# Routing in batches of two groups, with a shorter choice of the two experts, its VectorE operations spread between the large ones, and the scatters begun three steps sooner

## The chip, the cores and the metric

The kernel runs on one core of one Trainium2 chip. The metric is the device time of one execution in microseconds. An execution has one span, from the first to the last instruction; there is no exchange with other cores.

## The reference

The input x holds 128 graphs of 128 nodes with 128 features. Four blocks follow each other, each with a layer norm before it and a residual around it:

```
x = x + gnn0(layernorm(x), adj)      # attention with one head, elu
x = x + ffn0(layernorm(x))           # 8 experts 128->256->128, relu, the top 2 of 8 by gate logits
x = x + gnn1(layernorm(x), adj)      # attention with four heads of 32, elu
x = x + ffn1(layernorm(x))           # 8 experts, gelu, the top 2 of 8 by softmax probability
```

The gate gives each of the 16,384 nodes eight logits. In layer 0 the weights of the two chosen experts are a softmax over the two logits alone; in layer 1 they are the two values of the softmax over all eight. Both are the exponentials of the logits less the largest one, divided by a sum: of two exponentials in layer 0, of eight in layer 1.

## The kernel before, in words

All of x lies in SBUF (`X`, one row of 133 numbers for each node: 128 features, mean and inverse deviation, the two expert weights, and the node's number). A layer `l` has two stages.

**Attention stage.** It goes over 32 groups of four graphs in steps `t`. A step is a pipeline: each engine has its own program, written out in order, and in step t it works on several groups at different depths. VectorE (`step`, L1054) takes row maxima of the scores of group t-2, the leaky part, the moments of group t and of group t-5 (the second norm), the elu of group t-4 and the gate logits of group t-7. GpSimd (L439 to L455) works out the inverse deviations (L397, L399), normalises the group (L405, L408) and then issues the scatters. In layer 1 a step has four units `u`, one for each graph of a group, and everything of the second half of the pipeline runs one step later (`later`).

**Routing inside the attention stage, before.** A batch is four groups, 16 graphs (`RQ = 4`, `RG = 16`). When their logits are all in `lg`, VectorE's `choose` (L992) finds the largest and the second largest logit of each node, the lower index winning a tie. It does so in four pieces, one at the end of each of four steps (in layer 1 in unit 2). The pieces are chains: a helper, `link`, has VectorE wait for each operation's result right behind it. Each piece thus has 6 to 8 operations one after the other, 27 in all. The result is a one-hot over the 28 pairs of experts (`pc`, L1017) and two weights per node, written into `X`. TensorE's `ranks` (L620) then counts, with one matmul by a triangular matrix and 16 by a matrix of ones (L630, L632), how many nodes of each pair stand before each node, and VectorE's `place` (L1039, five operations) makes row numbers of it in `idx_rows` and moves on the bases. `ranks` writes the same PSUM bank (`G_`) as the gate logits. So `ranks` waits until the logits before it are taken (`lg_done`), and the next `logits` on TensorE waits for `slots_done`, which `place` sets with its last operation.

**Scatters.** GpSimd waits for `slots_done` and issues one indirect DMA for each graph (L453), four in each step, from step 15 on in layer 0 and from step 16 on in layer 1. They write every row of `X` into the region of its pair in DRAM (`rows_by_pair`). There are 128 for each layer. Steps in which GpSimd has nothing else to do hold only scatters.

**Between the stages.** When the last batch is placed, VectorE makes a plan of tiles (21 links), and SyncE and ScalarE write 28 blocks of empty rows behind the 28 regions (`zero_ends`, L290). SyncE starts to load tiles only when all 128 scatters and all 28 blocks have landed.

**Expert stage.** It goes over 155 tiles of 128 rows, each row of a tile belonging to the same pair of experts: load, normalise, transpose, 8 matmuls up (L687), activation, 8 matmuls down (L700), weighting, and an indirect DMA back (L475). Nothing in it is changed.

Of the kernel before, what the change touches and what calls it, by code (L numbers as in the profile page):

```python
# [30 lines left out]
ALU = mybir.AluOpType  # L31
ACT = mybir.ActivationFunctionType
AX_X = mybir.AxisListType.X

P = 128
QG = 4
TQ = 8
RQ = 4
NE = 8
# [13 lines left out]
def build_program(nc, x, adj, gnn_w, gnn_a, gate_w, gate_b, w1, b1, w2, b2, consts, out):  # L53
# [4 lines left out]
    RG = QG * RQ  # L58
# [6 lines left out]
    ROUTE_LINKS, PLACE_LINKS, PLAN_LINKS, PACK_LINKS = 24, 3, 21, 8  # L65
# [7 lines left out]
    with ExitStack() as ctx:  # L73
# [26 lines left out]
        def two(name, shape, dt=F32):  # L100
# [32 lines left out]
        lg = sb("lg", [P, RG, NE])  # L133
        m1 = sb("m1", [P, RG])
        lm = sb("lm", [P, RG, NE])
        EX = sb("EX", [P, RG, NE])
        eq = sb("eq", [P, RG, NE])
        c1 = sb("c1", [P, RG])
        oh = sb("oh", [P, RG, NE])
        lgb = sb("lgb", [P, RG, NE])  # L140
        l2 = sb("l2", [P, RG, NE])
        sel = sb("sel", [P, RG, NE])
        tmp8 = sb("tmp8", [P, RG, NE])
        code = sb("code", [P, RG])
        den = sb("den", [P, RG])
        cw = sb("cw", [P, RG, NE])
        cwh = sb("cwh", [P, RG, NE])
# [5 lines left out]
        cst = sb("cst", [P, 3 * NE + 5 * NPAIR])  # L153
        revidx, pow2, pow2x2 = (cst[:, k * NE:(k + 1) * NE] for k in range(3))
        pairconst, region, grow_region, grow_lower, grow_upper = (
            cst[:, 3 * NE + k * NPAIR:3 * NE + (k + 1) * NPAIR] for k in range(5))
# [5 lines left out]
        wpair = sb("wpair", [P, RG, 2])  # L162
# [42 lines left out]
        route, lm_done, EX_done, pc_done = sem("route"), sem("lm_done"), sem("EX_done"), sem("pc_done")  # L205
# [68 lines left out]
        def of_batch(t, b):  # L274
            if isinstance(b, int):
                return t[:, RG * b:RG * b + RG]
            return t[:, bass.ds(b * RG, RG)]
# [81 lines left out]
        def _(pool):  # L359
# [77 lines left out]
            for l in range(2):  # L437
                for t in range(NQ + 15 + l):
# [43 lines left out]
        def _(pe):  # L482
# [14 lines left out]
            for l in range(2):  # L497
# [110 lines left out]
                def logits(t, j, B):  # L608
# [5 lines left out]
                    if j == 3 - l and not (isinstance(t, int) and B < 3):  # L614
                        pe.wait_ge(slots_done, l * NB + B - 2)
# [6 lines left out]
                def ranks(t, j, B):  # L622

                    if j != 2 or not there(t, 14, NQ):
                        return
                    width = (RG + 1) * NPAIR
                    pe.wait_ge(pc_done, l * NB + B - 2)

                    pe.wait_ge(lg_done, l * NQ + (min(t - 6, NQ) if isinstance(t, int) else t - 6))
# [6 lines left out]
                def step(t, j, B):  # L636
                    if l == 0:
                        turn(t, j, 0)
                        transposes(t, j)
                        logits(t, j, B)  # L640
# [3 lines left out]
                        ranks(t, j, B)  # L644
                        transposes2(t, j)
                    else:
                        late = later(l, t, j, B)
                        for u in range(4):
# [3 lines left out]
                            if u == 0:  # L652
                                transposes2(*late[0:2])
                                ranks(*late)
# [6 lines left out]
                            else:  # L661
                                scores(t, j, u)
                                logits(*late)
# [4 lines left out]
                attention_steps(pe, step, 11 + l)  # L668
# [39 lines left out]
        def _(act):  # L708
# [9 lines left out]
            for l in range(2):  # L718
# [76 lines left out]
                def exp_logits(t, j, B):  # L795
                    if j == 3 and there(t, 11, NQ):
                        act.wait_ge(lm_done, l * NB + B - 1)
                        act.activation(EX[:, :, :], lm[:, :, :], ACT.Exp).then_inc(EX_done, 1)

                def step(t, j, B):  # L800
                    if l == 0:
# [9 lines left out]
                        exp_logits(t, j, B)  # L811
                    else:
                        late = later(l, t, j, B)
                        for u in range(4):
# [10 lines left out]
                            else:  # L825
                                copy_sums(t, j)
                                copy_h(t, j)
                                exp_logits(*late)

                attention_steps(act, step, 8 + l)  # L830
# [32 lines left out]
        def _(dve):  # L863
# [22 lines left out]
            for l in range(2):  # L886
# [98 lines left out]
                def first_of(link, values, peak, onehot):  # L985

                    link(dve.tensor_tensor(eq[:, :, :], values, each(peak, NE), ALU.is_equal))
                    link(dve.tensor_tensor(eq[:, :, :], eq[:, :, :], along(revidx, RG), ALU.mult))
                    link(dve.tensor_reduce(c1[:, :], eq[:, :, :], AX_X, ALU.max))
                    link(dve.tensor_tensor(onehot, eq[:, :, :], each(c1[:, :], NE), ALU.is_equal))  # L990

                def choose(t, j, B):  # L992


                    V = dve
# [214 lines left out]
```

## Time and profile before

| | |
|---|---|
| median of three runs | 1728.83 us (1726.56 to 1733.02) |
| the profiled execution's own time | 1734.63 us |
| its span | 1732.8 us |
| mean granted TensorE clock | 0.883 |
| PE busy | 1444.4 us, 83% |
| VectorE (DVE) busy | 1188.2 us, 69% |
| ScalarE (ACT) busy | 1211.5 us, 70% |
| GpSimd (POOL) busy | 1032.9 us, 60% |

The shares are averages over stages that differ. In the page's 40 slices the two expert stages show up as PE at 9 to 10 tenths, roughly from 430 to 790 us and from 1370 us to the end; the attention stages are what lies before each, and ahead of each expert stage is a stretch in which PE is nearly idle while the DMA engines have their highest share. Times of rows are microseconds from the start of the span. "L453" is line 453 of the kernel.

### The profile page before, as it was taken

To read this page: it belongs to the slowest core of one execution; us is meant where nothing else is said; L and a number is where in the kernel's file an instruction comes from. 1 tells how busy PE (TensorE), PEld (TensorE's weight loads), DVE (VectorE), ACT (ScalarE), POOL (GpSimd) and SP (SyncE) were. 2 spreads that over 40 slices of the span, in tenths; PEclk is the share of its full clock that TensorE was granted. 3 is DMA by queue.
4 is the path that set the end of the run, shared out by engine and by line. 5 is a ranking of instruction groups with operands and counts; after the bars stand their busy time and mean duration, and the time that the engine had idled before them with its cause. 6 is when DMAs were issued, how large, how long until landed. Compare 5 with 4: busy or idle time off the path is not lost. (4 is left out here: it accounts for less than half of the span.)

```text
span 1732.8 us, 37822 instructions
## 1 busy us (share of the span) xinstructions
PE 1444.4 (83%) x10678; PEld 1266.3 (73%) x10728; DVE 1188.2 (69%) x3675; ACT 1211.5 (70%) x3964; POOL 1032.9 (60%) x1226
## 2 busy tenths in 40 slices
PE   5887777631999999996899989899962499999998
PEld 4776666520888888985788778778751488988887
DVE  3787777762566666663788999999975266666665
ACT  3876666610788888883998888878840388888886
POOL 4648878776444444445465587787766444444444
PEclk9988888755999999996998888889965699999999
DMA  7100000032121222116200000000004112222221
GB/s 209 45 1 25 26 25 24 31 77 56 50 59 53 61 57 59 56 47 177 68 2 2 2 20 20 19 19 17 24 24 89 48 53 56 57 58 57 58 61 28
DMA packets 118316, 83.04 MB, mean 48 GB/s; under 512 B 23549, under 2 KB 109841, under 8 KB 118108
## 3 DMA queue, kind: packets, MB, share of 16 engines
q1 hardware_dynamic: 95964, 44.43, 10.3%
q0 software_dynamic: 18112, 34.27, 6.1%
q10 hardware_dynamic: 4032, 1.91, 0.7%
q8 instruction: 88, 1.44, 0.4%
q14 instruction: 120, 0.98, 0.2%
HBM read 42.43 MB, written 41.63 MB: 49 GB/s over the span
## 5 line engine op out<-in xcount | busy, mean ns | idle before, releaser
L854 ACT ACTIVATE hh<-bank,weights 128x128 f32<-128x128 f32 x1240 | 353.6, 368 | 134.9 <-PE bank L687 134.9
L700 PE MATMUL bank<-weights,hh 128*128 128x128 f32 x2480 | 360.7, 289 | 0.0
L687 PE MATMUL bank<-xsT,weights 128*128 128x128 f32 x2480 | 331.6, 278 | 0.0
L700 PEld LDWEIGHTS bank<-weights,hh 128*128 128x128 f32 x2480 | 301.5, 192 | 37.4 <-issue 0.4
L453 POOL DMA_INDIRECT rows_by_pair<-X,idx_rows x256 | 261.8, 1023 | 85.8 <-issue 84.9
L687 PEld LDWEIGHTS bank<-xsT,weights 128*128 128x128 f32 x2480 | 305.5, 194 | 0.0
L475 POOL DMA_INDIRECT out_dram<-yo,xs x155 | 167.8, 1082 | 200.6 <-DVE yo L1162 176.6
L475 POOL DMA_INDIRECT between_blocks<-yo,xs x155 | 170.4, 1099 | 186.2 <-DVE yo L1162 176.6
L846 ACT ACTIVATE weights<-experts 128x578 f32 x310 | 217.2, 701 | 53.2 <-issue 53.2
L757 ACT ACTIVATE ps<-es,negm 128x128 f32<-128x128 f32 x640 | 248.9, 404 | 0.1
L1149 DVE TENSOR_SCALAR xsn<-xs 128x128 f32<-128x128 f32 x310 | 113.1, 365 | 190.4 <-issue 158.4
L1159 DVE SCALAR_TENSOR_TENSOR ya<-bank,xs 128x128 f32<-128x128 f32 x310 | 108.8, 351 | 143.6 <-PE bank L700 142.0
L594 PE MATMUL bank<-hsb,pT 128*128 128x32 f32 (+1 forms) x1280 | 188.0, 296 | 0.3 <-ACT pT L767 0.3
L594 PEld LDWEIGHTS bank<-hsb,pT 128*128 128x128 f32 x1280 | 177.2, 214 | 0.6 <-issue 0.6
L680 PE MATMUL bank<-ident,xsn 128*128 128x128 f32 x310 | 85.9, 277 | 87.0 <-DVE xsn L1149 87.0
L1151 DVE COPY weights<-experts 128x578 f32 x310 | 142.9, 461 | 0.5
L749 ACT ACTIVATE rel<-bank 128x512 f32<-128x512 f32 x160 | 96.4, 603 | 59.8 <-DVE nmx L915 59.7
L849 ACT ACTIVATE xsT<-bank 128x128 f32<-128x128 f32 x310 | 90.5, 292 | 64.0 <-PE bank L680 64.0
L915 DVE TENSOR_REDUCE nmx<-bank 128x4 f32<-128x512 f32 x160 | 108.5, 678 | 36.7 <-PE bank L555 19.6
L575 PE MATMUL bank<-ident,ps 128*128 128x128 f32 x640 | 110.1, 299 | 26.7 <-ACT ps L757 19.3
L757 ACT ACTIVATION_READ_ACCUMULATOR ps<-es,negm 128x1 f32 x640 | 130.3, 204 | 0.0
L399 POOL TENSOR_TENSOR mv<-mv,neghalf 128x8 f32<-128x8 f32 (+1 forms) x75 | 117.5, 1566 | 6.3
(159 smaller groups left out, 2712.6 us busy)
## 6 DMA issues: line engine op xcount, KB each, us to landing
xs<-rows_by_pair SPq DMA_DIRECT2D x310, 66.5 KB
X<-in_x_dram SPq DMA_DIRECT2D x32, 256.0 KB, 4.1
X<-between_blocks SPq DMA_DIRECT2D x32, 256.0 KB, 4.0
experts<-in_L_ffn_W_dram SPq DMA_DIRECT2D x32, 128.0 KB, 2.4
rows_by_pair<-X,idx_rows POOLq DMA_INDIRECT x256, 2.4
between_blocks<-yo,xs POOLq DMA_INDIRECT x155
out_dram<-yo,xs POOLq DMA_INDIRECT x155
rows_by_pair<-no_row SPq DMA_DIRECT2D x29, 66.5 KB
```

Of the source, the lines that this page charges most:

```text
L399: pool.tensor_tensor(var, var, neghalf[:, 0:(hi - lo) * QG], ALU.pow).then_inc(rstd, 1)
L453: pool.indirect_dma_start(rows_dram, bass.IndirectOffsetOnAxis(ap=idx_rows[l][:, n:n + 1], axis=0), X[:, n, :], None).then_inc(scattered, 16)
L475: pool.indirect_dma_start(result, bass.IndirectOffsetOnAxis(ap=xs[j][:, ROW - 1:ROW].bitcast(U32), axis=0), yo[j % 4][:, :], None, bounds_ ...
L575: mm = pe.transpose(PT_[:, i * P:(i + 1) * P], ps[k][:, i * P:(i + 1) * P], ident[:, :])
L594: mm = pe.matmul(O_[ph % 2][:, c], p_i, hsb[ph][:, c], start=True, stop=True)
L687: mm = pe.matmul(HH_[k][:, c * P:(c + 1) * P], wst[k][:, c // 2, (c % 2) * P:(c % 2 + 1) * P], xsT[k % 2][:, :], start=True, stop=True)
L700: mm = pe.matmul(y, hh[k % 2][:, 2 * e + c, :], wst[k][:, e, SECOND + c * P:SECOND + (c + 1) * P], start=False, stop=(e == c == 1))
L757: ins = act.activation(ps[k][:, i * P:(i + 1) * P], es[k][:, i * P:(i + 1) * P], ACT.Exp, bias=negm[ph if l == 0 else u][:, i:i + 1], accu ...
L846: act.activation(wst[j % 4][:, 1, :], experts[:, bass.ds(expert, 1), :].rearrange("p a c -> p (a c)"), ACT.Copy).then_inc(staged_upper, 1)
L854: ins = act.activation(hh[k % 2][:, c, :], HH_[k][:, c * P:(c + 1) * P], func, bias=wst[k][:, c // 2, HID + c % 2:HID + c % 2 + 1])
L1149: dve.tensor_scalar(xsn[j % 4][:, :], xs[j][:, 0:P], xs[j][:, P:P + 1], xs[j][:, P + 1:P + 2], ALU.subtract, ALU.mult).then_inc(xsn_done, 1)
L1151: dve.tensor_copy(wst[j % 4][:, 0, :], experts[:, bass.ds(expert, 1), :].rearrange("p a c -> p (a c)")).then_inc(staged, 1)
```

## The change

The batch becomes two groups, 8 graphs (`BQ = 2`, `RG = 8`), so there are 16 batches in a layer. Each operation of the routing works on half the columns and is issued twice as often. `lg` holds two batches.

The choice of experts becomes `first` (7 operations, in step t for the batch with t - 9 = 2b), `second` (7, one step later) and `weights` (4, two steps later), 18 in all, and `place` has five as before, in the step of `weights`. The table entries are powers of two that fall with the expert's index, so a maximum of `eq * rev2` finds the lower index of a tie, and the code of a pair is the sum `c1 + c2` of two such maxima; which of the two weights belongs to the lower expert comes from comparing `c1` and `c2`. The exponential is taken of nine columns: the eight differences to the largest logit, and the second largest difference.

None of the operations is followed at once by a wait for itself. Each waits, before it starts, for the one ahead of it in its chain, and between the two, as a rule, the step has one of VectorE's large operations. In layer 0, `first(4)`, `first(5)` and `first(6)` follow each other at the end of a step; in layer 1 `first(2)` and `first(3)` stand side by side.

`ranks` runs in every second step instead of every fourth, with one matmul of 252 columns and eight of 224 down to 28, in place of one of 476 and sixteen of 448 down to 28. In layer 0 it moves from behind the scores to where the logits stood, and the logits move behind the scores; they still wait for `slots_done` of all batches placed so far.

The scatters of a layer begin at step 12 (layer 0) and 13 (layer 1). GpSimd's loop over the steps is three steps shorter in each layer, VectorE's and TensorE's one step shorter, ScalarE's one longer.

```diff
-                for t in range(NQ + 15 + l):
+                for t in range(NQ + 12 + l):
...
-                    b, part = divmod(t - 15 - l, RQ)
-                    if 0 <= b < NB:
-                        pool.wait_ge(slots_done, l * NB + b + 1)
+                    b, part = divmod(t - 12 - l, BQ)
+                    if 0 <= b < NR:
+                        pool.wait_ge(slots_done, l * NR + b + 1)
...
-                    if j == 3 - l and not (isinstance(t, int) and B < 3):
-                        pe.wait_ge(slots_done, l * NB + B - 2)
+                    placed = min(max((t - 11) // BQ + 1, 0), NR)
+                    wait(pe, slots_done, l * NR + placed)
...
+                def first(t, n):
+                    b, exists = batch(t, 9)
...
+                    N = l * NR + b
+                    values, mine = lg[:, b % 2 * RG:(b % 2 + 1) * RG, :], lm[:, :, 0:NE]
+                    if n == 0:
+                        dve.wait_ge(lg_done, l * NQ + (b + 1) * BQ)
+                        ins = dve.tensor_reduce(m1[:, :], values, AX_X, ALU.max)
+                    else:
+                        dve.wait_ge(first_chosen, N * FIRST_LINKS + n)
+                    if n == 1:
+                        ins = dve.tensor_tensor(mine, values, each(m1[:, :], NE), ALU.subtract)
+                    elif n == 2:
+                        ins = dve.scalar_tensor_tensor(eq[:, :, :], mine, 0.0, along(rev2, RG), ALU.is_equal, ALU.mult)
+                    elif n == 3:
+                        ins = dve.tensor_reduce(c1[:, :], eq[:, :, :], AX_X, ALU.max)
+                    elif n == 4:
+                        ins = dve.tensor_tensor(oh[:, :, :], eq[:, :, :], each(c1[:, :], NE), ALU.is_equal)
+                    elif n == 5:
+                        ins = dve.scalar_tensor_tensor(l2[:, :, :], oh[:, :, :], NEVER, mine, ALU.mult, ALU.add)
+                    elif n == 6:
+                        ins = dve.tensor_reduce(lm[:, :, NE], l2[:, :, :], AX_X, ALU.max)
+                    ins.then_inc(first_chosen, 1)
...
                 def step(t, j, B):
                     if l == 0:
                         invert_sums(t, j)
                         maxima(t, j, 0)
+                        second(t, 0)
+                        weights(t, 0)
                         weigh(t, j)
+                        second(t, 1)
+                        weights(t, 1)
                         negated_leaky_max(t, j, 0)
+                        second(t, 2)
+                        weights(t, 2)
                         norm_moments(t, j, B)
+                        second(t, 3)
+                        weights(t, 3)
+                        place(t, 0)
                         leaky(t, j, 0)
+                        second(t, 4)
+                        place(t, 1)
+                        first(t, 0)
                         add_positive(t, j)
+                        place(t, 2)
+                        first(t, 1)
+                        place(t, 3)
+                        place(t, 4)
                         take_logits(t, j)
+                        first(t, 2)
+                        second(t, 5)
                         residual(t, j)
-                        place(t, j, B)
-                        choose(t, j, B)
+                        first(t, 3)
+                        second(t, 6)
+                        for n in range(4, FIRST_LINKS):
+                            first(t, n)
```

In layer 1 the same operations stand between those of the four units: `second(0..3)` and `weights` in unit 0, `second(4..6)` and `place(0..2)` in unit 1, `first(0..3)` and `place(3)`, `place(4)` in unit 2, `first(4..6)` in unit 3. The widths of `second`: three operations of 64 columns, one of 8, the one-hot of 224, two of 8; of `weights`: one of 64 (layer 1) or 8 (layer 0), one of 8, two of 16; of `place`: three of 224, one of 8, one of 28; of `first`: seven of 64.

## Rows read from the trace of the kernel before

**Rows 1.** Chain that ended last, summed by line.

```profile
by line: PE bank L700 9.7%; PE bank L687 8.1%; PE bank L695 1.9%; PE bank L680 1.0%; POOL rows_by_pair L453 0.4%; issue 0.3%; DMA rows_by_pair<-X,idx_rows 0.1%; DMA xs<-rows_by_pair 0.1%; POOLq L73 0.1%; SPq L348 0.1%; POOL out_dram L475 0.
```

**Rows 2.** Timeline, POOL, the drain of layer 0: start, length, engine, line, operation, [idle before <-releaser].

```profile
359.18 0.96 POOL L453 DMA_INDIRECT rows_by_pair<-X,idx_rows  x1 [0.30 <-issue]
...
400.23 0.96 POOL L453 DMA_INDIRECT rows_by_pair<-X,idx_rows  x1 [7.92 <-issue]
...
417.90 0.96 POOL L453 DMA_INDIRECT rows_by_pair<-X,idx_rows  x1 [0.30 <-issue]
```

**Rows 3.** Timeline, SyncE's queue, between the stages of layer 0.

```profile
378.48 15.22 SPq L290 DMA_DIRECT2D rows_by_pair<-no_row  x14
```

**Rows 4.** Timeline, POOL, attention of layer 0: steps 12, 15, 29, 30, 32.

```profile
100.24 1.67 POOL L399 TENSOR_TENSOR mv<-mv,neghalf 128x8 f32<-128x8 f32 x1
...
132.00 1.67 POOL L399 TENSOR_TENSOR mv<-mv,neghalf 128x8 f32<-128x8 f32 x1
...
285.13 0.25 POOL L397 TENSOR_SCALAR mv<-mv 128x8 f32<-128x8 f32 x1
...
295.29 0.69 POOL L397 TENSOR_SCALAR mv<-mv 128x8 f32<-128x8 f32 x1
...
319.84 1.04 POOL L399 TENSOR_TENSOR mv<-mv,neghalf 128x4 f32<-128x4 f32 x1
```

**Rows 5.** Timeline, DVE, place of layer 0.

```profile
300.69 0.62 DVE L1047 TENSOR_TENSOR slm<-bank,base 128x448 f32<-128x448 f32 x1 [4.81 <-PE bank L632]
```

**Rows 6.** Timeline, PE, from the transposes to ranks, layer 0.

```profile
290.31 1.09 PE L510 MATMUL bank<-ident,xn 128*128 128x128 f32 x4 [3.13 <-POOL xn L408]
...
298.66 0.36 PE L630 MATMUL bank<-pc,lower 128*128 128x476 bf16 x1
```

**Rows 7.** Windows, layer 1: us, busy (count) of PE, PEld, DVE, ACT, POOL, clock, DMA.

```profile
1050.00:1100.00 50.00, 45.34 (x333) 39.84 (x338) 46.67 (x145) 42.32 (x156) 40.29 (x57) 0.83 0.06 18
```

**Rows 8.** Timeline, POOL, attention of layer 1: steps 13, 22 and 32.

```profile
946.03 1.89 POOL L399 TENSOR_TENSOR mv<-mv,neghalf 128x8 f32<-128x8 f32 x1
...
1082.23 0.25 POOL L397 TENSOR_SCALAR mv<-mv 128x8 f32<-128x8 f32 x1 [0.61 <-DVE mv L906]
...
1084.66 1.04 POOL L405 TENSOR_TENSOR xn<-X,mv 128x512 f32<-128x512 f32 x1
...
1096.15 0.21 POOL L430 CAST parts<-rest 128x32 bf16<-128x32 f32 x1
...
1235.63 1.04 POOL L399 TENSOR_TENSOR mv<-mv,neghalf 128x4 f32<-128x4 f32 x1
```

**Rows 9.** Windows, DVE alone: the five routing blocks of four steps, layer 1; third, sum.

```profile
1099.17:1104.00 4.83, 3.05 (x7) 1.00 0.01 2
...
sum 16.74, DVE 14.13; mean DVE 2.83
```

**Rows 10.** Windows, DVE alone, layer 0: a step's head; a place and a whole choice.

```profile
287.49:291.53 4.04, 3.88 (x21) 0.84 0.00 0
363.43:374.17 10.74, 9.81 (x32) 0.50 0.15 51
```

**Rows 11.** Timeline, DVE, parts of the latter.

```profile
365.40 0.17 DVE L1051 TENSOR_SCALAR idx_rows<-slotf 128x16 uint32<-128x16 f32 x1
365.48 0.18 DVE L1052 TENSOR_TENSOR base<-base,bank 128x28 f32<-128x28 f32 x1
...
366.15 0.29 DVE L1007 TENSOR_TENSOR lm<-lgb,m 128x128 f32<-128x128 f32 x1
366.36 0.28 DVE L987 TENSOR_TENSOR eq<-lgb,m 128x128 f32<-128x128 f32 x1
366.68 0.29 DVE L988 TENSOR_TENSOR eq<-eq,cst 128x128 f32<-128x128 f32 x1
```

**Rows 12.** Timeline, DVE, one small operation twice within a step of layer 1.

```profile
1072.34 1.00 DVE L924 SCALAR_TENSOR_TENSOR negm<-nmx 128x4 f32<-128x4 f32 x1
...
1077.95 0.15 DVE L924 SCALAR_TENSOR_TENSOR negm<-nmx 128x4 f32<-128x4 f32 x1
```

More of the change, by code:

```diff
@@ L639, in step @@
                         transposes(t, j)
-                        logits(t, j, B)
+                        ranks(t)
                         mix(t, j, 0)
@@ L643, in step @@
                         scores(t, j, 0)
-                        ranks(t, j, B)
+                        logits(t, j)
                         transposes2(t, j)
@@ L653, in step @@
                                 transposes2(*late[0:2])
-                                ranks(*late)
+                                ranks(late[0])
                             elif u == 1:
@@ L662, in step @@
                                 scores(t, j, u)
-                                logits(*late)
+                                logits(*late[0:2])
                             mix(t, j, u)
@@ new lines, in weights @@
+                def weights(t, n):
+                    b, exists = batch(t, 11)
+                    if not exists:
+                        return
+                    N = l * NR + b
+                    if n == 0:
+                        dve.wait_ge(EX_done, N + 1)
+                        if l:
+                            ins = dve.tensor_reduce(den[:, :], EX[:, :, 0:NE], AX_X, ALU.add)
+                        else:
+                            ins = dve.tensor_scalar(den[:, :], EX[:, :, NE], 1.0, None, ALU.add)
+                    elif n == 1:
+                        dve.wait_ge(weighed, N * WEIGHT_LINKS + 1)
+                        ins = dve.reciprocal(den[:, :], den[:, :])
+                    elif n == 2:
+                        dve.wait_ge(second_chosen, (N + 1) * SECOND_LINKS)
+                        ins = dve.tensor_tensor(num[:, :, :], is_first[:, :, :], each(EX[:, :, NE], 2), ALU.max)
+                    else:
+                        dve.wait_ge(weighed, N * WEIGHT_LINKS + 3)
+                        ins = dve.tensor_tensor(X[:, RG * b:RG * b + RG, P + 2:P + 4], num[:, :, :],
+                                                each(den[:, :], 2), ALU.mult)
+                    ins.then_inc(weighed, 1)
@@ L1084, in step @@
                             if u == 0:
+                                second(late[0], 2)
+                                weights(late[0], 2)
                                 norm_moments(t, j, B)
+                                second(late[0], 3)
+                                weights(late[0], 3)
                             elif u == 1:
-                                place(*late)
+                                second(late[0], 6)
+                                place(late[0], 2)
                             elif u == 2:
-                                choose(*late)
+                                place(late[0], 3)
+                                place(late[0], 4)
+                                first(late[0], 2)
+                                first(late[0], 3)
+                            else:
+                                first(late[0], 6)
                 def pack_b2():
```

190 lines of the change are left out of this document (99 added, 91 removed).

## The prediction

> **What bounds the kernel now.** I read the chain of waits first. What it names, the matmuls of the expert stage [rows 1], the diff leaves alone: 155 tiles a layer, the same matmuls, copies and stores. I take that stage at no change and look at what decides when it starts. There the chain holds L453, GpSimd's scatters, and their landing. So the timeline of GpSimd comes next. Between the stages of layer 0 it does nothing but scatters from 359.18 to 417.90 us [rows 2]: 40 of them, at (417.90 - 400.23) / 14 = 1.26 us each, with one pause of 7.9 us. The pause lies at the end of the 15.2 us in which SyncE's queue issues its half of the empty rows [rows 3]. VectorE's plan is long done by then, since the empty rows wait for it. So the expert stage starts when GpSimd's list of scatters is at its end. The chain of waits, which goes back only to the end of layer 1's drain, shows L453 there too [rows 1].
>
> Two bounds set how fast the steps before that drain go by.
>
> Layer 0, steps 12 to 32: 319.84 - 100.24 = 219.6 us, 10.98 a step. A step in which GpSimd has no wait takes 295.29 - 285.13 = 10.16 us [rows 4]. So GpSimd bounds most steps, and the rest, 20 x 0.82 = 16 us, are steps in which VectorE is late. The cause can be seen in one row: VectorE stands idle 4.81 us at `place` for `ranks`, while all else that it would do, the moments for GpSimd among it, is queued behind [rows 5].
>
> Layer 1, steps 13 to 32: 1235.63 - 946.03 = 289.6 us for 19 steps, 15.24 each. Here the window of 50 us has VectorE busy 46.7, PE 45.3 at clock 0.83, ScalarE 42.3 [rows 7]: VectorE bounds. GpSimd is close: one of its steps takes 1096.36 - 1082.23 = 14.1 us, and it then waits for VectorE [rows 8].
>
> **The change, part by part.**
>
> *Scatters three steps sooner.* Their number stays 128 a layer and their work on GpSimd is the same. Twelve leave the drain, 12 x 1.26 = 15.1 us per layer, and go into steps 12 to 14 (layer 1: 13 to 15), in which GpSimd has had none. In layer 0 those three steps took 132.00 - 100.24 = 31.8 us, three steps at GpSimd's full pace 30.5 [rows 4], so nothing is lost by filling them; in layer 1 steps with and without scatters hardly differ, as VectorE bounds both. The pause stays: the empty rows will again be issued with some 20 scatters still to come, as both move forward. If the pause were gone the gain is 8 us more a layer; if the traffic hits harder, it could double. I take the same. Sum: -30.
>
> *What is late next in the drain?* After the last logits come 7 + 7 dependent operations, `ranks`, `weights` and `place`. Today this tail, from the take of the last logits to the last `place`, is two batches long: 363.43 to 374.17 alone is one place and one whole choice, 10.7 us [rows 10]. The new one is about 7 us by the widths below. The drain is 28 x 1.26 + 7.9 = 43 us, so GpSimd stays last, with more than 20 us to spare for plan and table.
>
> *VectorE's routing.* Uncontended, old: place and choice take the 10.7 us above per 16 graphs, four steps. In layer 1 the blocks of four steps sum to 16.74 us [rows 9]; 1.7 of it is a wait for `ranks` (the block of 4.83 us, seven rows, is 3.05 busy), the remaining 4.3 over 10.7 I put down to contention with GpSimd. New: per 8 graphs 23 operations. Durations by width: 0.17 at 16 columns, 0.18 at 28, 0.29 at 128, 0.62 at 448 [rows 5, 11], so I estimate 0.22 at 64 and 0.39 at 224. What an operation costs depends on a wait: next to an independent one the starts are 0.08 apart (L1051 to L1052) and 0.21 (L1007 to L987), against 0.32 for the dependent pair L987, L988 [rows 11]. So an operation costs its duration less about 0.08 when its predecessor in the chain is far away, plus 0.03 when it is near. Spread out: 11 of 64 columns x 0.14 = 1.54, four of 224 x 0.31 = 1.24, eight tiny ones x 0.09 = 0.72, one near pair 0.11: 3.6 us per two steps, 1.8 a step, against 10.7 / 4 = 2.7 uncontended and 16.74 / 4 = 4.2 as it is.
>
> *Contention.* The same `negm` takes 0.15 us or 1.00 us within one step [rows 12], the long one while GpSimd normalises. The old routing has 17 operations with two SBUF inputs in four steps and loses 4.3 us, 0.25 each; the new has 26. At 0.25 each that is 1.6 a step. Bounds: 0 (all fall outside GpSimd's four large operations) and about 4 (each of the four blocks one operation for its whole 1.04 us [rows 8]). I take 1.6.
>
> The rule that fits is in the Trainium skill, "SBUF — State Buffer", section on the two separate sides: VectorE with two SBUF inputs and GpSimd reading SBUF take one port pair for a whole instruction, and the other side is fully blocked. The trace agrees in kind (0.15 against 1.00). It speaks against this change, since spreading puts more such operations beside GpSimd's; taken to its end it is the first rival.
>
> *`ranks`.* 17 matmuls over 4284 columns per four steps become 18 over 2520. The matmuls save about a third; the wait at `place` in layer 1 (1.7 per four steps) should go, as `ranks` has a unit's operations of VectorE in front of it. In layer 0 it now starts before `mix`, `project` and `scores` instead of after, so the 4.81 goes too. Bounds for the wait: 0 and 4.81 per place.
>
> *Logits behind the scores in layer 0.* What is late next: `take_logits` on VectorE now waits until TensorE has done the whole row from the transposes on, 298.66 - 290.31 = 8.35 us [rows 6], plus 1.3 for `ranks` in every second step. Behind it stand the residual and the head of the next step with the moments GpSimd needs, together about 6 us: 4.0 for the head [rows 10], the rest an estimate from the 128x512 and small durations. 8.4 + 1.3 + 6 = 15.7 after the end of a normalisation, where GpSimd has four scatters and a full step, 5.0 + 10.16 = 15.2 us, to do in between. In even steps 14.4. So it is just covered; I charge 10.3 instead of 10.16 a step. Also the logits wait for `place(4)` of the same step; as `place(4)` comes before the scores are through, at nothing, up to 2 us per second step if it doesn't.
>
> **The sum.**
> - Layer 0, steps 12 to 32: 20 x (10.3 - 10.98) = -14.
> - Layer 1, step 13 to 32: VectorE without routing 15.24 - 16.74 / 4 = 11.06; with it 11.06 + 1.8 + 1.6 = 14.5; GpSimd 14.1; the larger, 14.5: 19 x -0.74 = -14.
> - Steps 9 to 12, where routing begins a step sooner, and steps 32 to 37, where only the second half of the pipeline runs: no row here separates them; from the same per-step differences -0.7 over some eight steps less one step's routing more, -3, with -8 and +4 as bounds.
> - Drains: -30.
>
> Together -61: 1734.6 - 61 = 1674 for the profiled execution. That one stood 5.8 above the median of the runs, 1728.83, so the median comes to 1668.
>
> **The rivals.**
>
> *A, contention eats it in layer 1.* Each of GpSimd's four large operations blocks a routing operation for its whole length, 4 x 1.04 = 4.2 instead of 1.6: 17.1 a step, +1.9 on 15.24, +35 where I have -14: 1668 + 49 = 1717. Against full strength: between two routing operations there is mostly a large one that reads PSUM, behind which a GpSimd operation gets through. Half strength, no gain in the steps, is likelier: about 1682.
>
> *B, waits cost nothing, so spreading gains nothing.* Then only widths count: 46 operations at full duration, 11 x 0.22 + 4 x 0.39 + 8 x 0.17 = 5.3 per two steps, 2.7 a step. Layer 1 comes to 15.3, the gain of 14 is gone: 1682. The Trainium skill says this in "VectorE: DVE Perf Modes", the section on the drain: the next operation starts only when the pipe is empty, whatever the semaphores. Rows 11 show 0.21 against 0.32 for equal widths, so I give it little.
>
> *C, the drain is not shortened.* If the empty rows or the plan became last, or the pauses doubled: 1668 + 16 = 1684.
>
> *D, slower than before: round trips to TensorE.* VectorE now waits for `ranks` and, in the same step of layer 0, for logits that wait for `place(4)`, twice as often as before. There are 20 such places within the bounded steps of both layers. From 3 us of uncovered wait at each, 20 x 3 = 61, the gain is gone; at today's longest, 4.81 each, it is 96: 1764. For it: rows 5, the wait exists, and TensorE is busy 45 of 50 us. Against: `ranks` has a third of the work each time and, in layer 0, no scores before it.
>
> *E, better than I say:* GpSimd's own floor everywhere and little contention, 10.16 and 13.6 a step: -3 and -17: 1648.
>
> **Chances and range.** My forecast 0.50, E 0.13, B, C and the mild A together 0.25, full A 0.05 (0.03 of it faster by over 0.5%), D 0.07 (0.05 of it slower than before). The range is 1638 to 1704: it holds the first three groups and part of the unknown pause. A difference within 0.5%, 8.6 us, is what a measurement of this kernel can't tell from none. Faster 0.91, same 0.04, slower 0.05.
>
> **What would show it.** In the timeline of GpSimd the last scatter of layer 0 lies near 389 instead of 418, with 28 and not 40 alone at the end and one pause of 6 to 9 us. Steps of layer 0 are 10.2 to 10.5 apart, all alike, no step of 13. In layer 1 they are 14 to 15 apart, with little difference from one to the next. The successor of L1047 has idle time under 1 us; the take of logits in layer 0 has it instead, 1 to 5 us, without GpSimd waiting for moments. The new small operations show means near 0.2, with some at 1 us. I am wrong if steps of layer 1 stay at 15, if GpSimd waits for VectorE's moments in layer 0 as before, or if the drain holds a second pause.

## The result

The changed kernel takes 1702.4 us, median of four runs (1701.3 to 1706.1); the kernel before, run beside it, 1729.9. The ratio is 0.9845, 95% interval 0.982 to 0.987: faster by 1.6%, 27 us. Forecast were 61 us less, 1668, in 1638 to 1704. The median lies just inside that range, the gain is less than half of what was forecast.

The profiled execution has a span of 1700.8 us, 32.0 less than before. The steps' marks (start of GpSimd's power, L402 after, L399 before) and the last scatters cut both spans into the same parts. Lengths in us:

| part | before | after | after less before | forecast |
|---|---|---|---|---|
| layer 0, to step 9 | 74.1 | 75.9 | +1.8 | |
| layer 0, steps 9 to 12 | 26.1 | 30.3 | +4.2 | with the two rows of 32 on, -3 in all |
| layer 0, steps 12 to 32 | 219.6 (10.98 each) | 213.0 (10.65) | -6.6 | -14 |
| layer 0, steps 32 to 36 | 32.1 | 29.9 | -2.2 | |
| layer 0, step 36 to the last scatter | 65.9 | 46.4 | -19.5 | -15 |
| expert stage, to step 0 of layer 1 | 380.9 | 380.5 | -0.4 | 0 |
| layer 1, steps 0 to 13 | 147.3 | 146.7 | -0.6 | |
| layer 1, steps 13 to 32 | 289.6 (15.24 each) | 291.1 (15.32) | +1.5 | -14 |
| layer 1, steps 32 to 37 | 58.2 | 64.7 | +6.5 | |
| layer 1, step 37 to the last scatter | 65.7 | 49.6 | -16.1 | -15 |
| expert stage, to the end | 373.3 | 372.7 | -0.6 | 0 |

All of the gain is in the two drains, 35.6 us. The steps themselves together give nothing: 6.6 and 2.2 gained in layer 0, 6.0 lost before, 7.4 lost in layer 1.

The page of the changed kernel (busy us, share of the span, number of instructions):

```profile
span 1700.8 us, 38121 instructions
PE 1422.9 (84%) x10744; PEld 1262.0 (74%) x10744; DVE 1172.4 (69%) x3899; ACT 1217.5 (72%) x3980; POOL 1034.1 (61%) x1226
```

VectorE has 224 instructions more and is busy 16 us less. The timeline of GpSimd in the drain of layer 0, answering [rows 2]; the last column is idle time before, and what ended it:

```profile
356.29 0.95 POOL L456 DMA_INDIRECT rows_by_pair<-X,idx_rows  x1 [0.30 <-issue]
...
377.77 0.99 POOL L456 DMA_INDIRECT rows_by_pair<-X,idx_rows  x1 [5.04 <-issue]
...
395.52 0.96 POOL L456 DMA_INDIRECT rows_by_pair<-X,idx_rows  x1 [0.30 <-issue]
```

From 356.29 on there are 28 scatters alone, not 40, and one pause, of 5.0 us where it had 7.9. SyncE's half of the empty rows ([rows 3] before) now starts at 366.21:

```profile
366.21 15.30 SPq L293 DMA_DIRECT2D rows_by_pair<-no_row  x14
```

It is through with issuing at 381.5; GpSimd's list ends 15 us later and stays the last thing ahead of the expert stage.

The list of who waited for whom, changed kernel (us in total, times, longest), shows where the rest went:

```profile
POOL mv L400 <- DVE mv L911: 105.7, 46, 9.8
...
DVE lg L986 <- PE bank L621: 60.3, 30, 4.0
...
DVE den L1050 <- ACT EX L803: 23.7, 12, 2.0
...
DVE slm L1074 <- PE bank L636: 14.5, 11, 5.1
```

VectorE's wait at `place` for `ranks` ([rows 5]) has shrunk from 45.2 us in 15 times (L1047 in the kernel before) to L1074's 14.5 us in 11, for both layers. Two new waits stand in its place: L986, the take of the logits, 60.3 us, of which 55.8 in layer 0; and L1050, the first operation of the weights, in layer 1, 23.7 us in 12 times. The second has no term in the prediction's sum. L400, GpSimd's wait for VectorE's moments, is as long as before in all (107.0 us in the kernel before), but it has moved: 54.5 us in layer 0 instead of 76.8, and 51.2 in layer 1 instead of 30.2. VectorE and ScalarE around L1050, in the timeline of a step of layer 1:

```profile
1085.62 0.69 DVE L938 SCALAR_TENSOR_TENSOR es<-bank,rel 128x512 f32<-128x512 f32 x1
1088.05 0.27 ACT L803 ACTIVATE EX<-lm 128x72 f32<-128x72 f32 x1
1088.35 0.22 DVE L1050 TENSOR_REDUCE den<-EX 128x8 f32<-128x64 f32 x1 [2.04 <-ACT EX L803]
1088.49 0.68 DVE L920 TENSOR_REDUCE nmx<-bank 128x4 f32<-128x512 f32 x1
```

The exponential (L803) takes 0.27 us and its input has been ready for a step. But ScalarE's order has it as the last thing of its step, behind the exponentials and copies of unit 3, and VectorE's order has the first operation that needs it near the start of its next step. VectorE stands still 2.04 us, and the row maximum behind it (L920), for which ScalarE's `rel` waits, is late by as much. In the kernel before, the choice used that exponential in unit 2.

In layer 0 the take of the logits stands like this (timeline of VectorE):

```profile
265.51 0.18 DVE L1087 TENSOR_TENSOR base<-base,bank 128x28 f32<-128x28 f32 x1
269.70 0.19 DVE L986 TENSOR_TENSOR lg<-bank,gbias 128x32 f32<-128x32 f32 x1 [4.01 <-PE bank L621]
```

`place` is done at 265.7; the logits come four microseconds later, since TensorE makes them behind the scores now. Between steps 12 and 32 of layer 0 VectorE stands idle there 16 times, 37.4 us in all. But this idle time does not reach GpSimd. Here is GpSimd's wait for the moments between these two steps (total, times, longest), before and after:

```profile
POOL mv L397 <- DVE mv L906: 29.2, 7, 8.3
...
POOL mv L400 <- DVE mv L911: 0.5, 1, 0.5
```

So GpSimd bounds all these steps in the changed kernel, as forecast, and yet a step takes 10.65 us.

### The profile page after: what moved, and what is told of

Read it like the earlier page. It is cut to its first block and busy times, and to the rows that moved or that the text cites. A ratio compares the mean times of both kernels' runs of the same rounds, so it can differ in the third digit from the quotient of the medians.

```text
span 1700.8 us, 38121 instructions
## 1 busy us (share of the span) xinstructions
PE 1422.9 (84%) x10744; PEld 1262.0 (74%) x10744; DVE 1172.4 (69%) x3899; ACT 1217.5 (72%) x3980; POOL 1034.1 (61%) x1226
## 3 DMA queue, kind: packets, MB, share of 16 engines
q1 hardware_dynamic: 95964, 44.42, 10.3%
## 5 line engine op out<-in xcount | busy, mean ns | idle before, releaser
L597 PE MATMUL bank<-hsb,pT 128*128 128x32 f32 (+1 forms) x1280 | 192.0, 300 | 1.6 <-ACT pT L771 1.4
L597 PEld LDWEIGHTS bank<-hsb,pT 128*128 128x128 f32 x1280 | 182.4, 220 | 2.8 <-issue 2.5
L920 DVE TENSOR_REDUCE nmx<-bank 128x4 f32<-128x512 f32 x160 | 108.2, 676 | 33.8 <-PE bank L565 19.4
L761 ACT ACTIVATION_READ_ACCUMULATOR ps<-es,negm 128x1 f32 x640 | 126.1, 197 | 0.0
L402 POOL TENSOR_TENSOR mv<-mv,neghalf 128x8 f32<-128x8 f32 (+1 forms) x75 | 116.0, 1547 | 6.3
```

The lines of the kernel that those rows point to most:

```text
L402: pool.tensor_tensor(var, var, neghalf[:, 0:(hi - lo) * QG], ALU.pow).then_inc(rstd, 1)
L597: mm = pe.matmul(O_[ph % 2][:, c], p_i, hsb[ph][:, c], start=True, stop=True)
L761: ins = act.activation(ps[k][:, i * P:(i + 1) * P], es[k][:, i * P:(i + 1) * P], ACT.Exp, bias=negm[ph if l == 0 else u][:, i:i + 1], accu ...
```

## The experiments

All ratios below are to the kernel before, run beside each kernel on the same chip. The changed kernel has 0.9845 (0.982 to 0.987).

**e1, the exponential of layer 1 sooner.**

```diff
                             rectify(t, j, u)
+                            if u == 0:
+                                exp_logits(late[0])
                             exps(t, j, u)
...
                                 copy_h(t, j)
-                                exp_logits(late[0])
```

> The changed kernel with one operation of ScalarE moved: in layer 1 the exponential of the logit differences goes from the end of the step (behind the copies of unit 3) to unit 0 of the same step. Theory 1 (the missing wait): in the changed kernel VectorE stands idle 2.04 us in every second step of layer 1 at the first operation of the weights (L1050), which needs that exponential; VectorE sets the pace there, so the idle time is lost. Without it the steps of layer 1 fall from 15.3 to about 14.4 us (1.02 less per step) and the kernel gets 17 to 22 us faster than the changed one: about 1682. Rival (contention or another engine sets the pace): the idle time moves elsewhere, for example to waits for ScalarE's rel or to GpSimd's port, steps stay at 15.2 to 15.4 and the time within 4 us of the changed kernel: 1699 to 1704.

Measured: 1678.1 us against 1734.6, ratio 0.9668 (0.965 to 0.969), 0.018 below the changed kernel, some 30 us. The profiled execution is 22 us shorter than that of the changed kernel; forecast were 17 to 22. A step of layer 1 (13 to 32) takes 14.02 us instead of 15.32. The wait is gone in the timeline of VectorE:

```profile
1046.75 0.69 DVE L939 SCALAR_TENSOR_TENSOR es<-bank,rel 128x512 f32<-128x512 f32 x1
1047.36 0.21 DVE L1051 TENSOR_REDUCE den<-EX 128x8 f32<-128x64 f32 x1
1047.49 0.68 DVE L921 TENSOR_REDUCE nmx<-bank 128x4 f32<-128x512 f32 x1
```

The rival falls: the idle time doesn't move elsewhere. From step 13 to step 30, 926 to 1177 us, VectorE's timeline shows no row with idle time before it. The gain per step is larger than forecast, 1.30 and not 1.02. VectorE's idle time in these 19 steps was 25.0 us in the changed kernel, 20.3 of it at L1050 and 4.6 at `es` and the row maximum; in e1 it is 1.8. Steps 32 to 37 stay at 64.8 us.

**e2, the take of the logits of layer 0 one step later.**

```diff
                         maxima(t, j, 0)
+                        take_logits(t, j)
                         second(t, 0)
...
                         place(t, 4)
-                        take_logits(t, j)
                         first(t, 2)
```

with `take_logits` of layer 0 at a lag of 8 steps instead of 7.

> The changed kernel with one operation of VectorE moved in layer 0: the take of the logits goes from behind the scatter's placing in step t to the front of step t + 1, behind the row maxima. Theory 1 (the take waits for logits that now come behind the scores): in the changed kernel it costs VectorE 0.8 to 4.0 us of idle time in most steps, and the moments for GpSimd come late; a step of layer 0 falls from 10.65 us to GpSimd's own pace of 10.2 to 10.3 and steps 9 to 12 lose part of what they gained in length (30.3 us against 26.1 before the change). 8 to 13 us faster than the changed kernel: about 1691. Rival (GpSimd's pace in layer 0 is set by its own blocked operations, 2.40 us for its power in every second step instead of 1.68): idle time at the take goes and the steps stay at 10.6: within 3 us of the changed kernel.

Measured: 1695.3 us, ratio 0.9787 (0.976 to 0.982), 0.006 below the changed kernel, 10 us. In the profile steps 12 to 32 of layer 0 take 10.38 us each instead of 10.65, steps 9 to 12 26.9 us instead of 30.3: of the 4 us that the changed kernel had lost there, 3.4 were this wait. GpSimd's wait for the moments in steps 9 to 12, where it has no scatters yet, was 10.5 us before, 15.5 in the changed kernel and 11.0 here.

From step 12 on theory 1 does not explain the gain, since there was no wait of GpSimd to remove (0.5 us in 20 steps). The rival's mechanism fits: GpSimd's own operations get shorter, from 9.23 to 8.97 us busy a step. Its power (L402) between steps 12 and 32, shortest, median and longest in ns, in the changed kernel and in e2:

```profile
L402 POOL TENSOR_TENSOR mv<-mv,neghalf x20: 1670/1677/2402, 106.2 to 308.7; 128x8 f32<-128x8 f32 x20
...
L402 POOL TENSOR_TENSOR mv<-mv,neghalf x20: 1667/1706/1740, 101.8 to 299.3; 128x8 f32<-128x8 f32 x20
```

The long ones are gone in e2, though the rival had expected the steps to stay at 10.6. And 10.38 is what a step of GpSimd without any wait took already in the kernel before: in 13 such steps of 20 it took 10.01 to 10.61 us, 10.41 on average.

**e4, the scatters begun as late as before.** Only the two numbers 12 + l are 15 + l again.

```diff
-                for t in range(NQ + 12 + l):
+                for t in range(NQ + 15 + l):
...
-                    b, part = divmod(t - 12 - l, BQ)
+                    b, part = divmod(t - 15 - l, BQ)
```

> The changed kernel with the scatters begun as late as before the change: in step 15 of layer 0 and 16 of layer 1 instead of 12 and 13; routing as changed. It undoes the drain's part alone. If 12 scatters a layer at 1.26 us leave the drain by the early start, this kernel is 30 us slower than the changed one (1732), and the rest of the change is worth nothing: it stands within 5 us of the kernel before, 1730. Rival (scatters in steps 12 to 14 lengthen those steps, so part of the drain's gain was given back there): 20 to 25 us slower than the changed one only, 1722 to 1727.

Measured: 1728.0 us, ratio 0.9977 (0.996 to 1.000), 0.013 above the changed kernel, 23 us. From step 36 (37) to the last scatter the drains take 60.6 and 64.1 us, against 46.4 and 49.6 in the changed kernel: 28.7 us. But here layer 0 reaches step 36 at 346.4 us and the changed kernel at 349.1, and layer 1 needs 501.5 us to step 37 against 502.5. So the rival is right: 3.7 us were given back in the steps. And without the early scatters the whole rest of the change is worth 4 us.

**e5, a wait behind each operation of the choice.**

```diff
                     ins.then_inc(first_chosen, 1)
+                    dve.wait_ge(first_chosen, N * FIRST_LINKS + n + 1)
```

and the same in `second` and `weights`.

> The changed kernel with a wait for its own result right behind each of the 18 operations of first, second and weights, so that the next operation, large or small, starts only when it is done; all else is as changed. My theory of the cost (0.11 us more for an operation with a wait behind it): 18 x 0.11 = 2 us per two steps, 1 us a step where VectorE sets the pace; layer 1 gets 15 to 22 us slower, the kernel about 1720. Rival (a wait costs nothing, the pipe drains between operations anyway): within 4 us of the changed kernel, 1699 to 1706, and the starts of neighbouring operations are as far apart as their durations in both.

Measured: 1743.8 us, ratio 1.0055 (1.003 to 1.008): slower than the kernel before, and 0.021 above the changed kernel, 36 us. A step of layer 1 takes 17.04 us instead of 15.32, 3.4 us per two steps, or 0.19 for each of the 18 waits. The same pair of operations in both timelines, first e5, then the changed kernel:

```profile
1029.50 0.22 DVE L1007 TENSOR_REDUCE c<-eq 128x8 f32<-128x64 f32 x1
1029.76 0.69 DVE L938 SCALAR_TENSOR_TENSOR es<-bank,rel 128x512 f32<-128x512 f32 x1
...
1000.68 0.21 DVE L1030 TENSOR_REDUCE c<-eq 128x8 f32<-128x64 f32 x1
1001.17 1.64 DVE L906 BATCH_NORM_STATS2 st<-X 128x6 f32<-128x128 f32 x8 [0.28 <-DVE c L1030]
```

```profile
1068.77 0.22 DVE L1007 TENSOR_REDUCE c<-eq 128x8 f32<-128x64 f32 x1
1068.90 0.68 DVE L938 SCALAR_TENSOR_TENSOR es<-bank,rel 128x512 f32<-128x512 f32 x1
...
1073.92 0.21 DVE L1029 TENSOR_REDUCE c<-eq 128x8 f32<-128x64 f32 x1
1074.05 1.63 DVE L906 BATCH_NORM_STATS2 st<-X 128x6 f32<-128x128 f32 x8
```

With a wait between them the two starts are 0.26 apart, without 0.13. Ahead of the moments it is 0.49 against 0.13. My 0.11 was the right size for most pairs and too small for the one before the moments. The rest of the 0.19 is waiting for ScalarE: in the 19 steps VectorE's idle time at `es` and the residual, for `rel` and `ex`, rose from 2.4 to 16.7 us, 0.75 of the 1.72 us a step. What made ScalarE later I haven't taken apart. That the widths alone count, rival B of the prediction, is refuted.

**e3, both moves.**

> The changed kernel with both moves of the first job together: layer 1's exponential in unit 0 of the step (alone it made a step of layer 1 fall from 15.32 to 14.02 us), layer 0's take of the logits at the front of the next step (alone it made a step of layer 0 fall from 10.65 to 10.38 and steps 9 to 12 from 30.3 to 26.9 us). If the two are separate waits in separate stages they add: 0.9668 + 0.9787 - 0.9845 = 0.961 of the kernel before, within 0.003, about 1667 where the kernel before takes 1735. Rival: the two stages are coupled (what layer 0 gains is given back in the drain, or the clock falls for longer): 0.965 or more.

Measured: 1669.2 us against 1739.0, ratio 0.9602 (0.958 to 0.963). They add: 14.01 us a step in layer 1, 10.41 in layer 0. This is a gain of 4.0%, or 69 us.

**e6, without the small operation between the row maximum and the exponential.** The exponential is shifted by the plain row maximum in place of that of the leaky scores.

```diff
-                    dve.tensor_reduce(nmx[k][:, :], E_[k][:, :].rearrange("p (b c) -> p b c", b=4), AX_X, ALU.max,
+                    dve.tensor_reduce(negm[ph if l == 0 else u][:, :], E_[k][:, :].rearrange("p (b c) -> p b c", b=4), AX_X, ALU.max,
...
-                            negated_leaky_max(t, j, u)
```

> The kernel with both moves, and without VectorE's small operation that turns the row maximum into the maximum of the leaky scores (L929 of the changed kernel, four in a step of layer 1, one in layer 0): the exponential is shifted by the plain row maximum, which a softmax allows. In layer 1 that operation has two SBUF inputs and loses 0.85 us a step to GpSimd's port, the largest part of 2.3 us. Theory 1 (the loss belongs to GpSimd's operations: whichever operation of VectorE with two SBUF inputs comes next while GpSimd normalises pays): only its own 0.07 to 0.09 us four times a step is saved, the 0.85 moves to the operations behind it; a step of layer 1 falls by 0.3 to 0.4 us, the kernel by 6 to 9 us (ratio 0.004 to 0.005 lower than with both moves). Rival (the loss belongs to the operation): 1.2 us a step until GpSimd's own 13.6 us bounds: 10 to 20 us, ratio 0.006 to 0.012 lower.

Measured: 1660.8 us, ratio 0.9552 (0.953 to 0.958), 0.005 below e3. The number is the one that theory 1 gave, but that is luck: it does not come from where it said. Steps 13 to 32 of layer 1 fall only from 14.01 to 13.93 us; steps 10 to 13 fall from 45.1 to 40.0 us and steps 32 to 37 from 62.1 to 58.7. Nearly all of the 5.1 us is in one step, step 12, and goes with the granted clock (the number before the last two; e3, then e6):

```profile
898.70:917.40 18.70, 16.48 (x96) 14.73 (x96) 14.51 (x51) 12.88 (x47) 7.39 (x12) 0.66 0.01 1
...
896.10:910.10 14.00, 11.97 (x108) 10.71 (x107) 13.77 (x47) 12.32 (x47) 7.84 (x12) 1.00 0.01 1
```

Why the clock did not fall there in e6 no run shows. The length of the steps from 13 on doesn't decide about theory 1 either: GpSimd, at 13.7 us a step in e3 without its waits for the moments, left room for 0.3 us. For the theory itself the timeline of e6's VectorE says more:

```profile
1040.61 1.00 DVE L1077 TENSOR_SCALAR idx_rows<-slotf 128x8 uint32<-128x8 f32 x1
...
1050.02 0.16 DVE L1029 TENSOR_TENSOR is_first<-c 128x8 f32<-128x8 f32 x1
...
1051.16 1.01 DVE L1031 TENSOR_TENSOR is_first<-c 128x8 f32<-128x8 f32 x1
```

Against it, the changed kernel, in which L929 stands in those places:

```profile
1081.38 1.46 DVE L967 SCALAR_TENSOR_TENSOR hp<-hp,X 128x512 f32<-128x512 f32 x1
1082.76 1.00 DVE L929 SCALAR_TENSOR_TENSOR negm<-nmx 128x4 f32<-128x4 f32 x1
...
1080.10 0.15 DVE L1038 TENSOR_TENSOR is_first<-c 128x8 f32<-128x8 f32 x1
```

In steps 13 to 32 of the changed kernel `is_first` and `idx_rows` take 0.15 to 0.16 us each time; with L929 gone the second `is_first` (L1031) takes 1.01 all ten times and `idx_rows` 1.00 to 1.01 all nine. The operation that comes next pays. Summed over the steady steps of layer 1 (each VectorE operation's time above the usual one of its own form), the loss is 1.8 us a step in the kernel before, 2.3 in the changed kernel, 2.3 in e1 and 2.0 in e6, which has four operations with two SBUF inputs less. In the changed kernel 1.3 of it was L929's, so most of that moved. What else e6 saved in those steps turned into idle time, 0.4 us a step; GpSimd waits for the moments only 5.9 us in those 265, so it bounds too.

**e7, TensorE kept busy in the last steps of layer 1.**

```diff
+                    for _ in range(4 if l and t >= NQ - 2 else 0):
+                        pe.matmul(e[:, :], identb[:, :], along(maskneg[:, :], 4), start=True, stop=True)
                     pe.matmul(e[:, :], identb[:, :], along(maskneg[:, :], 4), start=True, stop=False)
```

> The kernel with both moves, and four extra matmuls of the mask (512 columns, overwritten by the next) ahead of each unit's scores from step 30 of layer 1 on: work for TensorE that no one needs. Steps 32 to 37 of layer 1 took 58.2 us before the change at a granted clock of 1.00, 1.00, 0.93 in the first three steps, and 64.7 us in the changed kernel at 0.66, 0.93, 0.69, since the shorter ranks leave TensorE less to do. Theory (the clock is the cause): with the filler the clock stays at 0.9 to 1.0 there, the steps come back to 58 to 61 us and the kernel is 4 to 6 us faster than with both moves. Rival (the clock falls as a consequence of another wait, or the filler costs what it gives back): steps of 63 us or more, the kernel within 2 us of it or slower.

Measured: 1672.1 us, ratio 0.9621 (0.960 to 0.965), no better than e3. Windows of one step each, steps 32 to 34 of layer 1 (us; busy and number for PE, PEld, DVE, ACT, POOL; granted clock; DMA), first e3, then e7:

```profile
1183.50:1196.80 13.30, 12.52 (x121) 11.45 (x119) 12.17 (x43) 12.19 (x46) 8.71 (x15) 1.00 0.07 22
1196.80:1210.60 13.80, 12.31 (x71) 10.61 (x71) 10.94 (x34) 12.12 (x47) 7.77 (x10) 0.67 0.06 20
1210.60:1225.80 15.20, 13.71 (x93) 12.60 (x91) 11.10 (x43) 11.14 (x43) 7.72 (x9) 0.72 0.06 20
```

```profile
1182.30:1198.00 15.70, 15.49 (x132) 12.52 (x130) 12.35 (x43) 12.92 (x47) 8.67 (x14) 1.00 0.06 19
1198.00:1210.90 12.90, 12.78 (x103) 9.70 (x101) 11.03 (x34) 11.62 (x44) 7.73 (x9) 1.00 0.07 22
1210.90:1224.90 14.00, 12.42 (x107) 10.66 (x105) 11.83 (x43) 11.03 (x43) 7.80 (x10) 0.97 0.06 21
```

The filler brought the granted clock from 0.67 and 0.72, partly at the lower level of 1.2 GHz, to 1.00 and 0.97, all but at 2.4 GHz. Two steps got 0.9 and 1.2 us shorter, the first 2.4 longer. The five steps together took 61.9 us, as against 62.1. But the matmuls of the mask, extra ones and others, take 7.8 us of TensorE in each of steps 32 and 33, where they took 1.7 and 2.3, and TensorE is busy for 15.49 of 15.70 and 12.78 of 12.90 us. So e7 can't tell what the lower clock costs by itself.

Another pair of runs says more. e2 and the changed kernel have the same program in layer 1, but steps 32 to 37 took 61.6 us at a mean clock of 0.73 in e2, and 64.7 at 0.68 in the changed kernel. The difference is in step 32 (the changed kernel, then e2):

```profile
1213.80:1231.10 17.30, 15.12 (x85) 13.51 (x86) 12.74 (x43) 12.79 (x47) 9.01 (x15) 0.66 0.05 17
...
1208.20:1222.60 14.40, 12.29 (x97) 11.03 (x98) 12.68 (x43) 12.19 (x45) 8.91 (x14) 0.88 0.06 21
```

VectorE does the same work in both, and PE is busy for 2.8 us more at the lower clock, over fewer matmuls. e1 and e3, which share their layer 1, differ in the same way: 64.8 us at 0.64 and 62.1 at 0.70. So about 3 of the 6.5 us by which these steps grew go with the clock, and they come and go between kernels that are the same in this layer. Which of the two is the cause, the clock or what TensorE did before it fell, no run separates.

**e8, the two moves, no small operation, the filler.**

> The two moves, without the small operation, and with the extra matmuls of the mask. If the three effects are independent, its ratio is that of the two moves less the two differences: 0.961 - 0.005 - 0.003 = 0.953. If the clock's fall in steps 32 to 37 is what the small operation's going makes worse or better, it comes out otherwise by over 0.002.

Measured: 1665.9 us, ratio 0.9584 (0.956 to 0.961). Forecast was 0.953 if the three effects were independent, and anything over 0.002 from that if not. It missed, because the filler brought nothing: e8 is 0.003 above e6 and e7 0.002 above e3, both within the intervals. e6 is the best version that was run: 4.5% faster than the kernel before, 3.0% faster than the changed one (0.9552 / 0.9845).

## Why the prediction was wrong

Two terms failed. One is a wait that the sum puts at nothing: VectorE's, for ScalarE's exponential in layer 1, 1.30 us a step. The other is GpSimd's pace in layer 0, taken as 10.3 us a step and measured at 10.65. In the order of its steps:

- **The drain.** Forecast -15 a layer and the same pause; -19.5 and -16.1 measured. The scatters that left it are worth the 15; the pauses, which the forecast left as they were, took 2.9 and 0.6 us less, which nobody foresaw. GpSimd stayed last, as said. That these steps were nearly free to fill held but for the 3.7 us of e4. Rival C is out.
- **GpSimd bounds layer 0.** Forecast 10.3 a step, 10.65 measured. That it bounds was right, and so was "just covered" from step 12 on: its wait for the moments went from 29.2 to 0.5 us, while VectorE got its idle time at the take of the logits, up to 4.0 us. What failed is GpSimd's own pace. I read 10.16 from one step between two starts of L397; the 13 steps of that trace without a wait take 10.41 on average. That is 0.25 of the 0.49 us by which 10.65 lies above 10.16; the 0.14 charged for the take covered a part. The other 0.24 is GpSimd's own operations being longer in the changed kernel: its power takes up to 2.40 us instead of 1.68, and its second operation of 128x512 (L411) 1.15 on average instead of 1.06. The prediction priced contention for VectorE's operations and put it at nothing for GpSimd's. The power in step 14:

```profile
127.02 2.40 POOL L402 TENSOR_TENSOR mv<-mv,neghalf 128x8 f32<-128x8 f32 x1
```

  That VectorE's operations hold them up is my reading; e2 agrees with it, as moving one of VectorE's operations ended the long powers, but no run took VectorE's operations away. Before step 12, where GpSimd has no scatters to do, the take's wait does reach it and costs 3.4 us (e2).
- **VectorE's routing in layer 1.** 1.8 us a step for the operations and 1.6 for their contention, on a base of 11.06: 14.5. In e1, where nothing else stands in the way, a step is 14.02. So the three terms together were half a microsecond too high; the 0.11 for a wait and the total of the contention were about right. What failed is a step that isn't in the prediction at all: it went through the waits of `ranks`, `place` and the logits, all on TensorE, and did not ask of `weights(0)`, moved from unit 2 to unit 0, when ScalarE has its input ready. That one wait, put at nothing, takes 1.30 us a step, more than all that the shorter choice gives: 15.32 and not 14.02, where the kernel before had 15.24.
- **Who pays for the port.** The prediction put the contention on the routing's operations. Its total is near the forecast (2.3 us a step, against 0.8 in the old base and 1.6 new), but nearly none of it is theirs: L929, L967 and the `mn` (L958) pay for about 2.0 of it. That the total agrees is luck. Rival A, 4.2 us a step on the routing's operations, is out. By the rule of "SBUF — State Buffer" in the Trainium skill, section on the two separate sides, whichever operation starts first, VectorE's or GpSimd's, has the pair for its whole length and the other is blocked. e6 agrees, as the 1.00 us moved to `is_first` and `idx_rows` when the blocked operation was removed.
- **Rival B**, from the section on the drain of "VectorE: DVE Perf Modes" in the Trainium skill, is refuted by e5 with 0.13 against 0.26 us. The same section of the Trainium skill also says that an operation which is not held back starts earlier, and the 0.13 agrees with that.
- **Rival D** named the right kind of mechanism, a round trip to another engine at each of the batches' steps, 2 us and twice as often as before. In layer 1 it had the wrong engine. In layer 0 it had the right one, and VectorE waited 2.2 us each time (55.8 in 25), but GpSimd set the pace there. The price stayed under the 3 us from which it would have decided.
- **Steps 32 to 37 of layer 1.** Part of a term of -3 in all, measured +6.5. Idle time of VectorE in these steps rose from 5 to 14 us, spread over waits for `ex`, the logits and the row maximum. The exponential is not the cause (64.8 in e1). About 3 us go with the lower clock, by e2 against the changed kernel. Dropping the small operation brought 3.4 us back (e6). Why the clock falls in one run and not in the other, and what the rest is, stays open.

With both moves (e3) the gain is 69 us, near the 61 that had been forecast. The sum was that of a kernel whose new waits are all covered. That it comes so near is partly luck, though: in e3 steps 13 to 32 of layer 1 gave 23.5 us where 14 had been forecast, steps 12 to 32 of layer 0 gave 11.4 where it was 14, and steps 32 to 37 of layer 1 lost 3.9.

## What to carry to other kernels

When an operation moves forward within a step, look up the place of every one of its inputs in the order of the engine that makes it, the cheap ones too: a 0.27 us activation at the end of ScalarE's step cost VectorE 2 us in every second step. An engine that sets the pace pays for each wait in its queue, while 37 us of idle time on one that doesn't (VectorE in layer 0) cost almost nothing; so put the consumer of another engine's result where that engine has long passed it, here a step later or the producer three units sooner. A wait of VectorE on its own last result cost 0.1 to 0.4 us each time here: long chains are cheaper spread out, but only if no new wait comes in with the new places. And read an engine's pace from all its steps without a wait, not from one: here they differ by 0.6 us.

## What was not expected of the hardware

- The loss at the port that VectorE and GpSimd share changes little with VectorE's operations: 1.8 us a step in the kernel before, 2.3 in the changed kernel and e1, 2.0 in e6. Take the blocked operation away and another one is blocked. It can hit an operation with one SBUF input too: `idx_rows`, 8 columns, 1.00 us in e6, and `mn`, up to 1.13 us instead of 0.43, in the changed kernel.
- A wait on VectorE's own preceding result costs more ahead of the batch-norm statistics (0.49 us from start to start against 0.13 to 0.23) than ahead of an elementwise operation (0.26 against 0.13).
- The pause in GpSimd's scatters while the empty rows are written is not fixed: between 3.2 us (e4) and 7.9 us (before) in layer 0 and between 4.7 us (e4) and 7.6 us (e6) in layer 1. What sets it was not tried.
